# Attention order from issue-to-issue durations, two-part operand loads, tile pairs and inverses from PSUM

## The edit

- The second half's q and k of the first head group come in two parts. Tokens of the first part are loaded during the last group of the projections, after three of four groups are stored; the second part is loaded where the whole was.
- The chunks of that unit are split likewise: all heads' first two blocks of queries, then all heads' last two.
- Products, sums and denominators are issued in pairs of tiles: the transposed scores of two tiles, then the products of the two tiles before.
- Sums are of at most two tiles (`QUAD` 2, was 4).
- Row maxima have 8 slots (was 2), their small VectorE steps and the "rows" transposes are streams of their own in the order.
- VectorE takes the inverses of the denominators straight from PSUM; ScalarE copies only the products.
- The model's durations, hops and landing times are new, with a price for changing between narrow and wide matmuls; `BESIDE_PACE` is 2.0 (was 0.7).

```diff
-QUAD = 4
+QUAD = 2
+PAIR = 2
+NARROW = ("pv", "sum", "den")
+BESIDE_COST = 0.7
-ROWS_LAG = 7
+ROW_SLOTS = 8
...
+def early_rows(hg, g, r):
+    return (hg, g) == (0, QG - 1) and r < GT // 2
+
+def chunk_steps():
+    out = []
+    for hg, g in UNITS:
+        for some in ([range(0, GT // 2), range(GT // 2, GT)] if early_rows(hg, g, 0) else [range(GT)]):
+            out += [("chunk", hg, g, h, r, c) for h in range(HG) for r in some for c in range(chunks_of(g, r))]
+    return out
...
 def main_steps():
-    tiles = [(hg, g, t) for hg, g in UNITS for t in tiles_of(g)]
+    pairs = [(hg, g, t) for hg, g in UNITS for t in tiles_of(g) if t % PAIR == 0]
...
+            hg, g, first = pairs[n]
+            for t in range(first, first + PAIR):
+                out += [("st", hg, g, t, h) for h in range(HG)]
...
+            out += [("pv", hg, g, t) for t in some_tiles]
+            out += [("sum", hg, g, some[0]) for some in sum_groups(g) if some[-1] + lag in some_tiles
+                    or (last and some[-1] + lag > end)]
+            out += [("den", hg, g, t) for t in some_tiles if not any(t in some for some in sum_groups(g))]
...
+    def load_early_operands(sp):
+        before["heads_stored"](sp, KG - 1)
+        load_qk(sp, 0, QG - 1, 2, 0, qk_early_in)
...
         before["stored"](sp)
-        load_qk(sp, 0, 1)
+        load_qk(sp, 0, 1, 2, 1)
...
         elif kind == "take":
-            act.copy(y_den[:, n % 2, 0, :], ps[:, Y_BANK, :])
-            act.copy(y_den[:, n % 2, 1, :], ps[:, DEN_BANK, :]).then_inc(y_taken, 1)
+            act.copy(y_den[:, n % 2, 0, :], ps[:, Y_BANK, :]).then_inc(y_taken, 1)
...
-            den = y_den[:, n % 2, 1, P * r:P * r + P]
-            dve.reciprocal(den, den).then_inc(inverted, 1)
+            dve.reciprocal(y_den[:, n % 2, 1, some], ps[:, DEN_BANK, some]).then_inc(inverted, 1)
...
-LOAD_AT, BESIDE_AT, BESIDE_PACE = (KG - 1, "qkv", 0, 1), (KG - 1, "turn_qk", 0), 0.7
-LEAD, PACE, SLACK = 64, 1.02, 0.1
+LOAD_AT, BESIDE_AT, BESIDE_PACE = (KG - 1, "qkv", 0, 1), (KG - 1, "turn_qk", 2), 2.0
+LEAD, PACE, SLACK, TOGETHER, FLUSH = 64, 1.0, 0.0, 0.3, 1.0
+LOAD_EARLY_AT = (KG - 1, "turn_qk", 0)
...
-    LOADED = 12.0
+    LOADED = 14.5
     RELOADED = 10.0
-    HOP = 0.2
-    LANDED = 0.15
+    HOP = {"pe": 0.28, "act": 0.16, "dve": 0.15, "pool": 0.15}
+    FREED = 14.0
+    LANDED = {(0, 1, 0): 8.0, (0, 1, 1): 27.0}
+    SWITCH = 0.11
...
     while any(streams.values()):
-        ready = {n: r for n in streams if (r := open_to(n)) is not None}
+        ready = {n: r for n in streams if n != "small" and (r := open_to(n)) is not None}
+        if streams["small"] and ready.get("top", 1e9) > clock.now["dve"] + FLUSH:
+            emit("small")
+            continue
...
-        wish = (["top", "main", "early"] + finals if behind else ["main", "early"] + finals + ["top"])
+        wish = ["rows"] + (["top", "main", "early"] + finals if behind else ["main", "early"] + finals + ["top"])
         now = clock.now["pe"]
+        if out and out[-1][0] in NARROW and streams["main"] and streams["main"][0][0] in NARROW \
+                and ready["main"] <= now + TOGETHER:
+            emit("main")
+            continue
```

More of the change, by code:

```diff
@@ L796, in main_steps, with last_chunk @@
+def chunk_steps():
[4 more added lines that the diff above has]
+    return out
+def last_chunk(x):
+    hg, g, h, r, c = x[1:]
+    return r == GT - 1 and c == chunks_of(g, r) - 1
 def main_steps():
-    tiles = [(hg, g, t) for hg, g in UNITS for t in tiles_of(g)]
+    pairs = [(hg, g, t) for hg, g in UNITS for t in tiles_of(g) if t % PAIR == 0]
@@ L799, in main_steps @@
     out = []
[L800 to L805, removed]
+    for n in range(len(pairs) + 1):
+        if n < len(pairs):
+            hg, g, first = pairs[n]
+            for t in range(first, first + PAIR):
+                out += [("st", hg, g, t, h) for h in range(HG)]
+                out += [("cut", hg, g, t)] if triangular(g, t) else []
+                out += [("add", hg, g, t) for some in sum_groups(g) if t in some[1:]]
@@ L806, in main_steps @@
         if n > 0:
-            hg, g, t = tiles[n - 1]
-            out.append(("pv", hg, g, t))
-            last = t == tiles_of(g)[-1]
+            hg, g, first = pairs[n - 1]
+            some_tiles = range(first, first + PAIR)
+            end = some_tiles[-1]
+            last = end == tiles_of(g)[-1]
             lag = SUM_LAG if adder(hg, g) == "gpsimd" else 1
-            out += [("sum", hg, g, some[0]) for some in sum_groups(g) if some[-1] + lag == t
-                    or (last and some[-1] + lag > t)]
@@ L822, in tensor_time @@
 def tensor_time(step):
-    whole = {"st": 0.22, "pv": 0.92, "den": 0.92, "sum": 0.92}.get(step[0], 0.0)
+    whole = {"st": 0.23, "pv": 0.88, "den": 0.86, "sum": 0.86}.get(step[0], 0.0)
     return whole * (GTOK - first_query(*step[2:4])) / GTOK if whole else 0.0
@@ L845, in attention @@
     row_order = [x[1:] for x in steps if x[0] == "negate"]
-    row_slot = {x: n % 2 for n, x in enumerate(row_order)}
+    row_slot = {x: n % ROW_SLOTS for n, x in enumerate(row_order)}
     den_first, den_last, sums_before = {}, {}, {}
@@ L919, in y_stored, with load_qk @@
         eng.wait_ge(y_out[n % 2], 16 * (n // 2 + 1))
-    def load_qk(sp, hg, g):
+    def load_qk(sp, hg, g, pieces=1, piece=0, landed=None):
         a = hg % 2
         for tile, source, parts, n_tok in ((k_sb[a], k_t, (0, 1, 0), S // QG), (q_sb[a], q_t, (0, 0, 1), GTOK)):
+            width = n_tok // pieces
+            at = g * n_tok + piece * width
             for n, part in enumerate(parts):
-                src = source[hg, part, :, bass.ds(g * n_tok, n_tok)]
-                sp.dma_start(tile[DH * n:DH * n + DH, :, g * n_tok:g * n_tok + n_tok].bitcast(F32),
-                             src.rearrange("(h d) s -> d h s", h=HG)).then_inc(qk_in[a][g], 16)
+                src = source[hg, part, :, bass.ds(at, width)]
+                sp.dma_start(tile[DH * n:DH * n + DH, :, at:at + width].bitcast(F32),
+                             src.rearrange("(h d) s -> d h s", h=HG)).then_inc(landed or qk_in[a][g], 16)
     def load_pairs(sp, a):
@@ L1015, in divide @@
         eng.wait_ge(inverted, nth["invert", hg, g, end - 1])
+        eng.wait_ge(y_taken, nth["take", hg, g])
         y = y_den[:, n % 2, 0, P * first:P * end]
@@ L1027, in chunk @@
         n, a = nth["top", hg, g, h, r, c] - 1, hg % 2
-        if h == 0 and r == 0 and c == 0:
+        if early_rows(hg, g, r):
+            if h == 0 and r == 0 and c == 0:
+                pe.wait_ge(qk_early_in, 6 * 16)
+        elif h == 0 and c == 0 and (r == 0 or early_rows(hg, g, r - 1)):
             operand_wait(pe, hg, g)
@@ L1096, in denominators @@
         step = (kind, hg, g, t)
+        if step == den_first[hg, g] and unit_at[hg, g] > 0:
+            of = UNITS[unit_at[hg, g] - 1]
+            pe.wait_ge(inverted, nth["invert", *of, GT - 1])
         for h in range(HG):
@@ L1192, in vector_step @@
             if r == 0:
-                dve.wait_ge(y_taken, nth["take", hg, g])
-            den = y_den[:, n % 2, 1, P * r:P * r + P]
-            dve.reciprocal(den, den).then_inc(inverted, 1)
-    return {"sync": sync_part, "load_first_operands": load_first_operands, "gpsimd_start": gpsimd_start,
+                dve.wait_ge(tile_used, tile_at[hg, g, tiles_of(g)[-1]] + 1)
+                dve.wait_ge(sums_used, sums_before["take", hg, g])
+                if n >= 2:
+                    dve.wait_ge(y_out[n % 2], 16 * (n // 2))
+            some = slice(P * r, P * r + P)
+            dve.reciprocal(y_den[:, n % 2, 1, some], ps[:, DEN_BANK, some]).then_inc(inverted, 1)
+    return {"sync": sync_part, "load_first_operands": load_first_operands,
+            "load_early_operands": load_early_operands, "gpsimd_start": gpsimd_start,
             "add": add, "cut": cut, "divide": divide, "tensor_step": tensor_step,
@@ L1202, in attention @@
             "exp_done": exp_done, "unit_at": unit_at,
-            "exps": count["st"], "y_taken": y_taken, "takes": count["take"]}
+            "exps": count["st"], "y_taken": y_taken, "takes": count["take"],
+            "inverted": inverted, "inverses": count["invert"]}
 FINAL_TENSOR_TIME = {"early": 1.95, "proj": 0.65, "turn": 0.22, "inputs": 1.3, "hidden": 0.11, "inner": 0.92, "out": 0.87}
@@ L1266, in hold, with matmul @@
         self.now[engine] = start + time
-        return start + time + self.HOP
+        return start + time + self.HOP[engine]
+    def matmul(self, kind, ready, time):
+        switch = self.SWITCH if self.narrow != (kind in NARROW) else 0.0
+        self.narrow = kind in NARROW
+        return self.hold("pe", ready, time + switch)
     def final_bank(self, x):
@@ L1300, in ready @@
             ready = self.st_banks[self.sts % len(ST_BANKS)]
-            return max(ready, self.done.get(("rows", hg, g, h), 1e9)) if t == 0 else ready
```

(48 more changed lines are left out.)

16 lines of the change are left out of this document (9 added, 7 removed).

## What the kernel has to compute

```python
x = x + 0.5 * ffn(layernorm(x))
h = layernorm(x)
q, k, v = split(h @ Wqkv.T + bqkv)            # 16 heads, DH = 32
q = q * rope + rotate(q) * (1 - rope)         # k likewise
att = softmax(where(causal, q @ k.T / sqrt(DH), -inf))
x = x + (att @ v) @ Wproj.T + bproj
x = x + 0.5 * ffn(layernorm(x))
# ffn: s = x @ Win + bin; relu(s[..., None] * W1 + b1), summed with W2 over 16, + b2, @ Wout + bout
```

## Where the time went without the edit

| what | before |
| --- | --- |
| time, median of 2 runs | 704.35 us (701.75 to 706.94) |
| the profiled execution: its own time | 712.59 us |
| its span on the slowest core | 710.2 us |
| spans of all cores | 688.9 to 710.2 us |
| TensorE busy | 614.4 us (87%) |
| VectorE busy | 433.2 us (61%) |
| ScalarE busy | 292.2 us (41%) |
| GpSimd busy | 281.7 us (40%) |
| HBM read and written | 39.63 and 22.64 MB |

### One profiled run, no edit

One profiled execution on the slowest core, in us unless ns is written; L12 is line 12 of the kernel. 1 busy time (PEld: TensorE's weight loads), 2 busy tenths in 40 slices (PEclk: granted clock), 3 DMA queues, 4 the chain that ended last, 5 costly groups with the idle time before them and its releaser, 6 DMA issues. The chain is left out here.

```text
span 710.2 us, 8892 instructions; the slowest of 8 cores (688.9 to 710.2 us)
## 1 busy us (share of the span) xinstructions
PE 614.4 (87%) x3216; PEld 368.6 (52%) x3216; DVE 433.2 (61%) x1024; ACT 292.2 (41%) x620; POOL 281.7 (40%) x149
## 2 busy tenths in 40 slices
PE   1679989998998891999999799998999869999877
PEld 1436756776776660544445355454544424564443
DVE  4866866465352571888586667765776704755661
ACT  2533143211020020524555466563764635447454
POOL 0251510440522480412893519834497374201000
PEclk9979988886887675895799899998999955999798
DMA  8701253044149468991000960039200150000001
GB/s 223 238 30 59 90 163 119 1 136 145 60 127 181 116 177 162 206 186 33 16 1 1 207 149 2 1 75 214 69 1 0 22 202 1 0 1 1 30 31 59
DMA packets 55995, 62.74 MB, mean 88 GB/s; under 512 B 4208, under 2 KB 39280, under 8 KB 55888
## 3 DMA queue, kind: packets, MB, share of 16 engines
q1 hardware_dynamic: 55952, 62.18, 35.2%
HBM read 39.63 MB, written 22.64 MB: 88 GB/s over the span
## 5 line engine op out<-in xcount | busy, mean ns | idle before, releaser
L1136 ACT ACTIVATE s_probs<-ps 128x512 f32<-128x512 f32 (+3 forms) x384 | 164.9, 495 | 151.4 <-PE ps L1065 148.2
L1165 DVE TENSOR_REDUCE s_chunk_max<-ps 128x1 f32<-128x512 f32 x192 | 127.9, 684 | 45.7 <-PE ps L1037 45.3
L1037 PE MATMUL ps<-s_k,s_q 96*128 96x512 f32 (+1 forms) x320 | 127.1, 456 | 26.8 <-DMA s_q<-q_t 20.2
L444 PE MATMUL ps<-f_w_mm,f_xt 128*128 128x512 f32 x480 | 135.4, 443 | 3.5 <-DVE f_xt L590 3.5
L1065 PE MATMUL ps<-s_q,s_k 106*128 106x512 f32 (+3 forms) x384 | 128.4, 401 | 4.0 <-ACT s_probs L1136 3.4
L444 PEld LDWEIGHTS ps<-f_w_mm,f_xt 128*128 128x128 f32 x480 | 104.0, 220 | 27.5 <-DVE f_xt L590 5.2
L359 POOL TENSOR_TENSOR f_products<-f_qkv,f_rope 128x512 f32<-128x512 f32 x48 | 60.4, 1286 | 143.7 <-DVE f_qkv L620 140.9
L1065 PEld LDWEIGHTS ps<-s_q,s_k 106*128 106x128 f32 x384 | 72.5, 208 | 65.5 <-ACT s_probs L1136 31.1
L1037 PEld LDWEIGHTS ps<-s_k,s_q 96*128 96x128 f32 x320 | 63.8, 210 | 80.7 <-DVE s_chunk_max L1165 26.8
L1162 DVE CUSTOM_DVE_ANT_0 ps<-ps,s_masks_bf 128x256 f32<-128x256 f32 (+1 forms) x128 | 71.2, 562 | 45.1 <-PE ps L1037 44.9
L1082 PE MATMUL ps<-s_probs,s_v 128*32 128x512 f32 (+3 forms) x768 | 89.7, 542 | 10.3 <-POOL s_probs L891 9.4
(11 more groups left out here) (101 smaller groups left out, 693.3 us busy)
## 6 DMA issues: line engine op xcount, KB each, us to landing
s_k<-k_t SPq DMA_DIRECT2D x24, 512.0 KB, 13.3
k_t<-f_qk_parts SPq DMA_DIRECT2D x32, 256.0 KB, 3.3
s_q<-q_t SPq DMA_DIRECT2D x24, 256.0 KB, 15.1
q_t<-f_qk_parts SPq DMA_DIRECT2D x16, 256.0 KB, 2.9
v_all<-f_qkv SPq DMA_DIRECT2D x4, 1024.0 KB, 4.8
s_v<-v_all SPq DMA_DIRECT2D x8, 512.0 KB, 15.9
f_x_sb<-in_x SPq DMA_DIRECT2D x3, 1024.0 KB, 7.5
f_qkv<-in_w_qkv SPq DMA_DIRECT2D x4, 768.0 KB, 13.0
```

What stands on the lines that cost most here:

```text
L444: mm = pe.matmul(ps_q[:, use % 2, :], xt[:, 1, x_part, kc, P * j:P * j + P], w_mm[:, w_part, kc, D * n:D * n + D], start=kc == 0 and (x_pa ...
L1037: mm = pe.matmul(bank[:, 0:width], q_sb[a][0:3 * DH, h, row:row + P], k_sb[a][0:3 * DH, h, GTOK * c:GTOK * c + width], start=True, stop=True)
L1136: act.activation(probs[:, tile % PROB_SLOTS, h, c0:GTOK], ps[:, ST_BANKS[n % len(ST_BANKS)], c0:GTOK], ACT.Exp)\
L1165: dve.tensor_reduce(largest, scores, AX_X, ALU.max).then_inc(max_free, 1)
```

## Expected

TensorE was taken to bound the kernel where the change acts. Terms of -10 - 5 + 4.5 - 4 = -14.5 us, with some 2 us from the clock, made 16.5 us less: 688 us, range 674 to 701 us.

## Measured

The kernel now needs 6.3% less time.

The changed kernel takes 0.937 of the time before, 95% interval [0.932, 0.941]: 6.3% faster. The median of its 11 executions was 669.25 us: times given here are medians over all executions of a kernel, while ratios leave out those in which one die ran at a lower granted clock, here six of the 11. The other five lie between 659.84 and 662.53 us. The kernel before, executed again beside it, had a median of 713.4 us.

A forecast was written before the change was run, and what follows sets the result against it.

The forecast's parts named there:

- the first one: In attention: TensorE sets the pace, busy for 29.68 of 30 us at the full granted clock, while the other engines idle.
- The last stage stays as it is: Output projection and feed-forward, after attention: no change in time was counted.
- The clock: TensorE's stretch at a low clock of 0.72 gets shorter, some 2 us saved.
- The hand-over: Between projections and attention: 10 of the 14.1 us wait for the second half's queries saved, as loads still crowd each other.
- The predicted way to a slower time: Added chunks hold up projections, early loads delay last stores, clock lowered more often: 712 us; slower by over 2%, chance 0.07.
- The cut: In attention: products wait 9.5 us on the triangular cut; pairs give a tile more of scores to hide behind, 5 us saved.
- The sums: In attention: eight more sums are 32 more matmuls on TensorE at 0.142 us each, 4.5 us added.
- The changes of width: In attention: pairing halves changes between full-width and 32-column matmuls; as an estimate, 4 us of gaps saved.

## Review

### Why the prediction was wrong

The direction was right, the size was not: 688 us (674 to 701) was predicted, 16.5 us less than before, and a ratio of 0.937 [0.932, 0.941] is 44 us less. Below, a unit is the attention of four heads for half of the core's queries; there are eight, and stage times are medians of four profiled cores.

**The main cause.** About two thirds of the gain come from the new order in which attention's steps are issued, in which TensorE stops less and runs longer at its full clock. The six units from the second to the seventh shrank by 25 us (263.6 to 238.4 us): TensorE's idle time in them fell from 23.0 to 11.6 us and the time at half clock (1.2 of 2.4 GHz) from 55.3 to 17.7. The last stage, the output projection and feed-forward, gave 5 us more. With both the early load and the pairs of tiles undone the kernel still took 0.960 [0.951, 0.968] of the time before, and those units 238.5 us. The rest, 2.4 to 3.0%, comes from the load of the second half's queries and keys in two parts: with the load late and whole, and all else as in the full change, the ratio was 0.967 [0.958, 0.977], where the full change had 0.937 and, measured again, 0.944.

Which part of the order is the cause was not separated. These were each undone alone and cost nothing that could be measured: the model's new durations (0.938), sums of two tiles (0.937), the free streams of row steps (0.932), the new end of a unit (0.942). The parts cover for one another: put alone into the kernel before, pairs of tiles took 17 of the 25 us from the six units (246.8 us), yet taken out of the full change they left them at 239.1 us. Never undone were the rules by which the next step is picked (no slack, narrow matmuls kept together), eight slots for row maxima in place of two, and the landing times and freed banks that the model now knows. That one of them is the cause is argued, not shown.

**The step that failed** is the first one: that TensorE, once attention runs, is busy for 29.68 of 30 us at the full clock while the other engines idle. The prediction took one window for the whole of attention, so its sum had no term for TensorE's stops there but the wait for the cut. That window was the fullest at full clock. From 300 to 600 us the same core of the kernel before reads:

```profile
300.00:600.00 300.00, 275.49 (x1677) 140.64 (x1676) 193.92 (x509) 162.81 (x365) 177.43 (x78) 0.88 0.26 59
```

TensorE was idle for 24.5 us of 300, at a mean clock of 0.88. Units 4 to 6 had it idle for 8.65 of 140.1 us (2.35 of 128.2 after), and unit 7 for 9.9 of 35.9, at a mean clock of 0.66. Nor did the other engines idle in the window that was taken: GpSimd was busy for 24.67 of its 30 us.

**The last stage, put at nothing.** "The last stage stays as it is" had no reason beside it. The stage moved from 53.7 to 48.8 us, and its time at half clock from 20.6 to 6.9 us. With pairs alone in the kernel before it took 58.1 us, 24.2 of them at half clock.

**The clock, mis-sized.** "Some 2 us" were counted for a shorter stretch at a low clock of 0.72. That figure was the mean of a window, in which 17.1 us were at half clock and the rest at full. Behind the first unit the half clock was granted for 86 us before and for 34 us after; ahead of its end it did not shrink (53.8 us before, 64.9 and 58.0 in two profiles after). In unit 7 before, TensorE worked 7.14 of 11.30 us in short stretches; then 34.1 us ran at half clock, with 4.1 matmuls per us where it made 5.4 behind. The Trainium skill, page "TensorE: Matmul & The Clock Gate", section "HAM oscillation — how this bites in real kernels", says that idle gaps put the array back to its lower clock, so that the work behind a wait starts cold. The trace agrees in that the clock fell to 0.50 behind idle time, here several stops of 0.97, 0.57, 2.08 and 0.54 us with work between them. But low clock and idle time come together, and no run changed one without the other; what each is worth by itself stays open.

**The hand-over, too simple.** Before, TensorE waited 14.1 us for the second half's queries between the projections and attention, and 10 of them were counted. The load in two parts is worth more: up to the end of the first unit the kernel took 309.1 us with it and 324.4 us without, 15.3 more. But compared with the kernel before (312.1 us) this stretch fell by only 3.0 us, since the rest of the change costs 12.3 us there, or 6.4 with single tiles (318.5 us). That cost is not idle time: with the late load TensorE idled 58.6 us in the stretch (62.3 before), but 76.8 us of it were at half clock (53.8 before). The predicted way to a slower time, with later projections, delayed stores and a clock lowered more often, thus happened in part, only smaller than the gain: on core 1 the last matmul of the projections started at 248.7 us (239.2 before), with 13 score chunks ahead of it (8 before, so not twice as many). The waits on core 5 from 205 to 262 us show one chain behind it. Before:

```profile
ACT f_qk_parts L525 <- DMA q_t<-f_qk_parts: 3.5, 1, 3.5
```

and with the full change:

```profile
ACT f_qk_parts L527 <- DMA q_t<-f_qk_parts: 13.4, 1, 13.4
DVE f_qk_parts L639 <- ACT f_qk_parts L527: 9.5, 3, 8.5
PE ps L1056 <- DVE s_chunk_max L1183: 10.4, 2, 9.4
```

A store of q holds ScalarE's next cast for 13.4 us (3.5 before), VectorE waits for the cast, and the maxima that free the score chunks' banks stand behind it in VectorE's order, so TensorE stops for 9.4 us in the middle of the projections. With the load late this stop was still 4.3 us on that core, and 7.8 with single tiles as well, so the early load is not all of it. The Trainium skill, page "DMA: Bandwidth & Descriptors", section "Issuing engines are not separate DMA queues", says that all transfers run on the same 16 DMA engines and interleave. That fits a store that lands later; no run here moved the stores to show it.

**The cut, right in the trace.** The products wait for GpSimd to cut the triangle out of a tile. Five us of that wait were counted as saved, and it fell by 5.5 (9.5 to 4.0).

**The sums, right by luck.** Eight more sums were counted as 32 matmuls, 4.5 us of TensorE. Its time in sums on core 1 rose by 4.9 us (26.7 to 31.6), but the trace holds 64 more matmuls (192 to 256), since each sum is eight of them; at the price that was used, 0.142 us each, they would be 9.1 us. A sum took less after the change, 0.99 us in place of 1.11, and the two errors cancelled. With sums of four again the ratio was 0.937 [0.930, 0.944], no worse than the full change.

**The changes of width, too small, and yet little gained.** Four us were taken as an estimate for fewer changes between full-width and 32-column matmuls. A change costs 0.10 to 0.11 us (522 against 409 ns, 330 against 235), and 110 fewer make 11 to 12 us. The Trainium skill, page "TensorEngine Tiling (Array Packing)", section "Key Properties", says that a change of tiling mode drains the engine. The 522 against 409 ns fit that, though no run shows the drain itself. Issuing after single tiles again brings back 96 of the changes, yet it gave back only 0.7 to 1.4% (ratio 0.951), nothing in the total with the load late (0.960 against 0.967), and nothing in units 4 to 6, which took 128.2 us on core 1 either way. Pairs pay in unit 7, by hiding the cut (33.2 us without them, 27.9 and 26.0 in two profiles with them), and in unit 8 (62.6, and 59.7 and 59.8), and lose some of it up to the end of the first unit (305.3, and 309.1 and 310.7). Put alone into the kernel before they came to 0.989 [0.976, 1.002] in all, as what they took from attention was partly given back ahead of it and in the last stage.

### What to carry to other kernels

One full window does not speak for a stage: cut the span at the program's own boundaries, and for each piece take busy time, idle time and granted clock. Many stops of a microsecond by different releasers, with the low clock that came along with them, were worth more here than the one long wait that topped the list. A sum may come out right with its count and its price both wrong, so check the count against the trace. An equal time before and after may be two opposite effects; only a run with one of them undone tells.
